# The second group's inner values in banks 2 to 5, begun between the last sums and the outputs of tile 15

## The edit

The second group's inner values are put into banks 2 to 5. TensorE issues the group's first chunk (8 blocks) behind the last `a_turn` of tile 15, with `d_turn` of that tile after the third block; the outputs of tile 15 follow, and the other 24 blocks behind them. ScalarE loads the Gelu table and does the first 8 Gelus ahead of `normalise` of tile 15, and the other 24 behind it. TensorE's wait for `res_ok` is now behind the blocks.

```diff
--- before.py
+++ after.py
@@ -66,7 +66,7 @@
 BIG = 2.0 ** 60
 LOOP_ALIGN = 48
 
-HB = ((1, 2, 4, 5), (4, 5, 6, 7))
+HB = ((1, 2, 4, 5), (2, 3, 4, 5))
 RING = 3
 AHEAD = 3
 LOWEST = -3.0e38
@@ -703,6 +703,22 @@
                         c = i * 2 + p
                         pe.wait_ge(S["xn_lo_ok"], c + 1)
                         hidden_blocks(grp, c, p, range(EB))
+
+            def next_hidden(grp, t):
+
+                c = grp * CG
+                pe.wait_ge(S["xn_lo_ok"], c + 1)
+                pe.wait_ge(S["sp_evac"], 2 * t + 4)
+                pe.wait_ge(S["d_cut"], 2 * ND * (t + 1))
+                hidden_blocks(grp, c, 0, range(3))
+                d_turn(t, 1)
+                pe.wait_ge(S["ct_used"], 2 * t + 1)
+                hidden_blocks(grp, c, 0, range(3, EB))
+                for part in range(4):
+                    outputs(t, 1, part, min(t + 3, TILES))
+                pe.wait_ge(S["xn_lo_ok"], c + 2)
+                hidden_blocks(grp, c + 1, 1, range(EB))
+                hidden_values(grp, (1, CG // 2))
 
 
             def scores(t, q, half):
@@ -822,10 +838,7 @@
                     pe.wait_ge(S["sp_evac"], 1)
                     turn_parts(0, 1)
                 else:
-                    pe.wait_ge(S["d_cut"], 2 * ND * t0)
-                    pe.wait_ge(S["ct_used"], 2 * t0)
                     pe.wait_ge(S["res_ok"], t0)
-                    hidden_values(grp, (0, CG // 2))
                 pe.wait_ge(S["hid_done"], len(HB[0]) + (grp + 1) * CG * EB)
                 if not grp:
                     for n in range(2):
@@ -839,9 +852,12 @@
                     tile(t0 + TG - 2 + p, p, False)
                 t = t0 + TG - 1
                 a_turn(t, 1, 2 * NA - 1)
-                d_turn(t, 1)
-                for part in range(4):
-                    outputs(t, 1, part, min(t + 3, TILES))
+                if grp + 1 < GROUPS:
+                    next_hidden(grp + 1, t)
+                else:
+                    d_turn(t, 1)
+                    for part in range(4):
+                        outputs(t, 1, part, TILES)
 
 
         @block.scalar
@@ -967,15 +983,20 @@
                 f(n, n, ACT.Exp, scale=-0.5).then_inc(S["rlen_ok"], 1)
             def hidden_values(grp):
                 act.preload_act_table_set("gelu_and_others")
-                done = 0
+                done = 1
                 if not grp:
-                    done = 1
                     act.wait_ge(S["xn_done"], CHUNKS)
                     for n in range(EB):
                         act.wait_ge(S["hid_full"], n + 1)
                         f(hidden[:, n, 0:CH], ps[:, HB[0][n % len(HB[0])], :], ACT.Gelu).then_inc(S["hid_done"], 1)
                         if n == 3:
                             scores_out(1, 1)
+                else:
+                    for n in range(EB):
+                        act.wait_ge(S["hid_full"], grp * CG * EB + n + 1)
+                        f(hidden[:, n, 0:CH], ps[:, HB[grp][n % len(HB[grp])], :], ACT.Gelu).then_inc(S["hid_done"], 1)
+                    normalise(grp * TG - 1, 1)
+                    act.wait_ge(S["ct_used"], 2 * grp * TG)
                 with act.Fori(grp * CG + done, (grp + 1) * CG) as c:
                     for n in range(EB):
                         act.wait_ge(S["hid_full"], c * EB + n + 1)
@@ -1048,8 +1069,6 @@
                 t0 = grp * TG
                 if not grp:
                     scores_out(0, 0)
-                else:
-                    act.wait_ge(S["ct_used"], 2 * t0)
                 hidden_values(grp)
                 if not grp:
                     gap_exp(0)
@@ -1064,7 +1083,8 @@
                     tile(t0 + TG - 2 + p, p, False)
                 a_weight(t0 + TG - 1, 1, 2 * NA - 1)
                 normalise(t0 + TG - 2, 0)
-                normalise(t0 + TG - 1, 1)
+                if grp + 1 == GROUPS:
+                    normalise(t0 + TG - 1, 1)
 
 
         @block.vector
```

## The computation

```python
def _L0_ffn_ref(x, gamma, wq, keys, table_down, table_up):
    xn = _rmsnorm(x, gamma)
    q = xn @ wq.T                                   # 2 x 8 heads x 64
    sim = jnp.einsum('pbnhd,hkpd->pbnhk', q, keys)  # 2 x 32 keys a head
    ...
    scores, pk = jax.lax.top_k(all_scores, TOPK)    # 16 of all pairs of keys
    wd = table_down[indices]
    wu = table_up[indices]
    h = jnp.einsum('bnd,bnhkd->bnhk', xn, wd)
    h = gelu(h, exact) * softmax(scores)
    return jnp.einsum('bnhk,bnhkd->bnd', h, wu)

x = _layernorm(x + attention_layer(x))
x = _layernorm(x + _L0_ffn_ref(x, ...))
```

## Baseline

| | |
|---|---|
| time, median of 3 runs | 847.01 us (846.33 to 852.02) |
| the profiled execution's own time | 848.89 us |
| its span in the profile | 847.1 us, 18975 instructions |
| granted TensorE clock, mean | 0.981 |
| TensorE matmul busy | 791.3 us (93%) |
| ScalarE busy | 692.1 us (82%) |
| VectorE busy | 640.1 us (76%) |
| GpSimd busy | 380.2 us (45%) |
| chain that ended last | TensorE 82%, ScalarE 7%, VectorE 5%, issue 3% |

### Profiler output for the unedited kernel

The page is one execution under the profiler, slowest core; times in us unless marked ns, Lnnn a source line. Parts: engine busy times, 40 slices in busy tenths (PEclk is TensorE's granted clock), DMA queues, the critical chain, the costliest instruction groups (busy, mean ns, idle before and its releaser), DMA issues.

```text
span 847.1 us, 18975 instructions
## 1 busy us (share of the span) xinstructions
PE 791.3 (93%) x4515; PEld 609.6 (72%) x4515; DVE 640.1 (76%) x3413; ACT 692.1 (82%) x1207; POOL 380.2 (45%) x449
## 2 busy tenths in 40 slices
PE   5896889989969799999999999998999999999997
PEld 4332454756638688888888888776888888888886
DVE  3357556782177699999999999705999999999982
ACT  3787444455488899999999999788999999999996
POOL 0100004505333456565655657533565656556552
PEclk9999899999989999999999999999999999999999
DMA  8000000000000000000000000000000000000000
GB/s 222 1 0 0 0 1 0 0 1 0 0 9 8 7 5 17 10 9 19 9 9 12 16 9 11 20 4 7 5 18 10 9 19 9 9 13 15 6 8 14
DMA packets 23192, 11.43 MB, mean 13 GB/s; under 512 B 2396, under 2 KB 23024, under 8 KB 23152
## 3 DMA queue, kind: packets, MB, share of 16 engines
q1 hardware_dynamic: 23152, 10.98, 4.7%
HBM read 4.68 MB, written 2.10 MB: 8 GB/s over the span
## 4 chain that ended last, share of the span: by engine, by line
PE 82%; ACT 7%; DVE 5%; issue 3%; DMA 1%; SPq 1%; POOL 0%; DVEq 0%; ACTq 0%; POOLq 0%
PE ps L538 26%; PE ps L535 14%; PE ps L728 11%; PE ps L734 9%; PE ps L770 7%; PE ps L679 3%; PE ps L696 2%; PE ps L698 2%; PE ps L697 2%; ACT arena L892 1%; ACT arena L896 1%; PE ps L653 1%; PE ps L654 1%; PE ps L655 1%; DVE arena L1138 1%
## 5 line engine op out<-in xcount | busy, mean ns | idle before, releaser
L538 PE MATMUL ps<-ident,arena 128*128 128x128 f32 x1933 | 294.7, 275 | 9.6 <-DMA arena<-in_x 9.3
L538 PEld LDWEIGHTS ps<-ident,arena 128*128 128x128 f32 x1933 | 243.0, 142 | 51.5 <-issue 8.4
L1006 ACT ACTIVATE arena<-ps,arena 128x512 f32<-128x512 f32 x384 | 276.3, 720 | 1.2 <-PE ps L734 1.1
L999 ACT ACTIVATE arena<-ps,arena 128x512 bf16<-128x512 f32 x384 | 273.9, 714 | 2.0 <-PE ps L728 1.2
L728 PE MATMUL ps<-sel,att_lo 128*128 128x512 f32 x384 | 191.8, 500 | 1.1 <-ACT arena L1006 0.7
L469 POOL TENSOR_TENSOR arena<-arena 128x512 f32<-128x512 f32 x128 | 131.7, 1051 | 105.2 <-DVE arena L1293 100.4
L734 PE MATMUL ps<-arena,neg_ident 128*128 128x512 bf16 x384 | 146.8, 382 | 7.7 <-ACT arena L999 7.7
L1361 DVE SCALAR_TENSOR_TENSOR arena<-ps,arena 128x512 f32<-128x512 f32 x128 | 95.7, 748 | 47.3 <-PE ps L535 46.9
L478 POOL TENSOR_TENSOR arena<-arena 128x512 f32<-128x512 f32 x64 | 81.9, 1279 | 103.4 <-DVE arena L1361 103.3
L728 PEld LDWEIGHTS ps<-sel,att_lo 128*128 128x128 f32 x384 | 73.2, 191 | 19.3 <-ACT arena L1006 13.1
L770 PEld LDWEIGHTS ps<-up,arena 128*128 128x128 f32 x512 | 76.1, 191 | 8.3 <-DVE arena L1368 2.0
(11 more groups left out here) (183 smaller groups left out, 1381.8 us busy)
## 6 DMA issues: line engine op xcount, KB each, us to landing
arena<-in_x SPq DMA_DIRECT2D x4, 512.0 KB, 6.5
arena<-xnT SPq DMA_DIRECT2D x32, 64.0 KB, 1.8
arena<-x2T SPq DMA_DIRECT2D x32, 64.0 KB, 1.9
out<-arena SPq DMA_DIRECT2D x32, 64.0 KB, 1.6
arena<-in_table_down SPq DMA_DIRECT2D x1, 512.0 KB
arena<-in_ffn_wq SPq DMA_DIRECT2D x1, 512.0 KB, 7.4
w<-in_W SPq DMA_DIRECT2D x2, 256.0 KB, 5.3
up<-in_table_up SPq DMA_DIRECT2D x1, 512.0 KB, 6.0
```

Of the source, the lines that this page charges most:

```text
L538: return mm(dst, src, idn, is_transpose=True, start=start, stop=stop, skip_group_check=True)
L999: f(pen[n % 2], ps[:, n % RING, :], ACT.Relu, bias=cutb[q][:, h:h + 1], scale=-BIG).then_inc(S["a_pen"], 1)
L1006: f(mexp[n % 2], ps[:, n % RING, :], ACT.Exp, bias=nbias[q][:, h:h + 1]).then_inc(S["a_exp"], 1)
```

## Forecast, written ahead of the run

The prediction took a chain of waits at the border of the groups, not one engine, as the bound. Its sum, 3.7 - 0.4, and 0.3 of a slow first block, about 3.6 us, gave 843.5 us, range 841.5 to 846.7.

## Measured

The edit saved 0.65% of the run time.

The changed kernel takes 843.28 us (median of 19, 842.58 to 845.50) where the kernel before takes 849.0 us on the same chip (median of 19, 845.8 to 852.19). The ratio is 0.9935, 95% interval 0.9923 to 0.9948: 5.5 us faster, between 4.4 and 6.5. The profiled execution took 843.99 us with a span of 842.2, against 848.89 and 847.1 before.

A forecast was written before the change was run, and what follows sets the result against it.

The forecast's parts named there:

- The sum for the border: Between the two groups: 3.7 us of idle TensorE filled, less 0.4 stall, and 0.3 of a slow first block, about 3.6 us.
- waits of 3.7 us: TensorE after tile 15's sums: 0.78 us waiting for VectorE, then 2.91 idle until ScalarE has normalised tile 15.
- new stall: TensorE has filled four banks by 557.1, the first value behind the normalise step is out at 557.5: 0.4 us.
- slow first block: First block of the second group's inner values: 0.3 us in the sum of the gain.
- Its points in time: Forecast times at the border: blocks from 546.35 us, outputs and residual to 554.4, normalise step's end at 556.8.
- the blocks are bound by TensorE: Second group's inner values: TensorE takes 0.68 us a block of three matmuls, ScalarE 0.58 us on each.
- the low clock behind the idle ahead of tile 16 stays: At tile 16: the 2.87 us idle stays, as does the low clock behind it, 0.69 over 5.5 us.
- The way to the other side: New stall or shifted loop code costs more than is saved: about 849 us; chance of slower by over 1% 0.03.

## Review

### Why the prediction was right, and which step of it missed

The main cause of the gain is that TensorE's wait for the end of tile 15 is filled with the next group's blocks. A block is three matmuls of inner values into one bank. From ScalarE's last weight of tile 15 to its first work on tile 16 (here called the border) the traces show 31.77 us before and 28.21 after: 3.56 us. With the old order of work put back in the new banks and the new code, that gain was gone: 849.01 us, 1.0014 of the kernel before [0.9996, 1.0032], and the border took 32.82 us, 1.4 of them by a low clock among the blocks.

- **The sum for the border** (waits of 3.7 us filled, less a new stall of 0.4, and 0.3 for a slow first block: 3.6 us) was right: 3.56. Its points in time hold within 0.35 us, though this execution came to the border 0.28 later: first block 546.35 forecast and 546.40 measured, end of the outputs 554.4 and 554.5, end of the normalise step 556.8 and 557.0, ScalarE's first work on tile 16 573.1 (576.73 less 3.6) and 573.45. The 0.3 was not measured by itself.
- **The new stall** of 0.4 us, since TensorE fills four banks while ScalarE still waits to normalise, came as forecast: by the spacing of the matmuls (0.23 us) the next block would have begun at 557.13, and it began at 557.50. The profile calls 0.21 of this idle.
- **That the blocks are bound by TensorE** and ScalarE catches up was right: 0.55 us a Gelu behind the normalise step against 0.68 a block. So ScalarE's idle time of 3.23 us ahead of that step costs no more than this stall.
- **Banks against order.** The new banks without the new order (outputs of tile 15 first, then all blocks) gave 1.21 us of the 3.56 in the trace, and a ratio of 0.9981 [0.9964, 0.9999] where the change as a whole gave 0.9935 [0.9923, 0.9948]. TensorE then filled four banks and waited 1.65 us for ScalarE's first Gelu. The rest needed the blocks ahead of the outputs, with the table load right behind ScalarE's last weight.
- **The step that missed** is that the low clock behind the idle ahead of tile 16 stays. The idle stayed (2.87 us in both), the low clock did not: 0.69 over 5.5 us before, 1.00 after, and from ScalarE's first work on tile 16 to TensorE's next wait 13.34 us became 11.80. So the spans of the two traces differ by 4.9 us, where the border alone would have given 3.3 (3.56 less the 0.28 of this execution's later arrival). That a low clock costs this much at that place was shown on the kernel before: with unread matmuls in its two idle times, or in the second alone, the low clock was gone and TensorE's start of tile 16 took 10.96 and 10.97 us instead of 12.51 to 12.55.
- **Why it did not fall there in the changed kernel** is not settled. With the same idle ahead of tile 16, the clock fell in four traces (the kernel before twice; the old order in the new banks; the kernel before with its first idle time filled) and did not in two (the changed kernel, and outputs first in the new banks). Both of those reach tile 16 sooner behind the last weight of tile 15. The place of the idle time, or chance, may decide; the runs do not tell which. The Trainium skill ("TensorE: Matmul & The Clock Gate", the section "What's actually happening") says that the number of slow matmuls at the start of one and the same kernel varies from run to run. The runs agree in so far as one kernel, the one before, was granted from 0.976 to 0.983 in executions of 846.4 to 850.8 us; that the fall ahead of tile 16 varies in the same way is not shown.
- **The rest of the measured 5.5 us is not explained.** The border gives 3.6, below the interval's 4.4. A low clock that comes in fewer executions is one candidate. The change removes an idle time of TensorE, the one ahead of the blocks; behind an idle time there the clock fell in one trace of four, and cost 1.4 us. The mean granted clock was 0.9824 in the 19 executions of the changed kernel and 0.9810 in 35 of the kernel before. If all time at the low clock counted as lost, which is too much where TensorE is not the limit, that is an estimate of 14.8 and 16.1 us, so 1.2 to 1.3 us less. But those 35 are of another series of runs, in which the kernel before took 847.6 us and not 849.0, so the two parts can't be added up to the 5.5. The experiments leave it open: unread matmuls in both idle times of the kernel before gave a ratio of 0.9985 [0.9969, 1.0002], and filling only one of them moved nothing that can be seen.
- **The time itself was hit partly by luck.** 843.5 us was forecast and 843.28 measured, but two errors cancel in this. The forecast went out from 847.0, the median of 3 runs of the kernel before, whose 19 runs have 849.0; and the gain was 5.5 us and not 3.6.
- **The way to the other side**, that shifted code or the new stall costs more than is saved, did not come: from TensorE's first wait in the tiles of the second group (0.25 us, within tile 16) to the end all eight traces last 257.0 to 257.2 us, with old code and new.

### What to carry to other kernels

Where one stage ends in a chain over several engines and the next only needs banks that are already free, issue a first piece of the next stage ahead of that chain, and move the waiting engine's table load there too; freeing the banks alone gave a third. Check that the engine behind is faster than the one in front (0.55 us against 0.68 here), since it must catch up what it misses in the chain. For gains under one per cent compare stretches between fixed points of two traces: the eight traces, with the same source up to the border, reached it 3.3 us apart, and 3.1 of these were there when the inner values of the first group ended (274.5 to 277.6 us).

### What the runs showed of the hardware

- An idle time of TensorE of 2.9 us may or may not be followed by a fall of the granted clock to its lower level (0.52 of full speed over 580 to 582 us in the kernel before, so 1.2 GHz nearly throughout): ahead of tile 16 it was in four traces of six. Ahead of the blocks it was not in the three traces with 2.88 to 2.91 us of idle time, and was in one with 2.54. Ahead of tile 0 of the first group, where TensorE is idle for 3.3 us, the clock fell in all eight traces.
- One fall at tile 16 cost 1.55 us (12.51 us against 10.96), one within the blocks 1.4 us (0.63 us a matmul instead of 0.39).
- ScalarE's table load took 1.28 us in every trace. The Trainium skill ("ScalarE: Activation LUTs", the section "What ACT_TABLE_LOAD costs") gives about 1283 ns for the load; the traces agree. The section of the Trainium skill adds about 1380 ns of drain for every switch to another set; these traces show none: at the border of the changed kernel the load begins 0.02 us behind ScalarE's last work and the first Gelu 0.01 us behind the load.
- The spread of one kernel's times goes with the granted clock only in part. The 35 executions of the kernel before reach from 845.4 us to 851.9; the two longest had 0.983 and 0.980, the shortest 0.982. What makes the rest of the spread is open.
